# Four batches written out without a loop, attention values from two rounded parts, maxima issued one tile further ahead

### What does this kernel compute?

```python
def _attention(x, W_q, W_k, W_v, W_o):          # b=4, l=512, dm=256, 16 heads of 16
    q = split(x @ W_q.T)
    k = split(x @ W_k.T)
    v = split(x @ W_v.T)
    attn = jax.nn.softmax(scale * jnp.einsum('bnqd,bnkd->bnqk', q, k), axis=-1)
    o = jnp.einsum('bnqk,bnkd->bnqd', attn, v)
    o = o.transpose(0, 2, 1, 3).reshape(b, l, dm)
    return o @ W_o.T

x = _L0_cond_ref(...)   # layer norm plus a conditioned bias
x = _L1_cond_ref(...)   # bottleneck of 128 with weights made from the condition, plus x
x = _L2_cond_ref(...)   # RMS norm, gated GELU of width 1024, 8-bit and ternary rounding, down
# _L3: attention, then a SwiGLU of width 1024
x = x + a_alpha * _attention(_ada_rmsnorm(x, t, attn_gamma_w, attn_beta_w), W_q, W_k, W_v, W_o)
return x + f_alpha * _swiglu(_ada_rmsnorm(x, t, ffn_gamma_w, ffn_beta_w), ...)
```

### What was edited?

The hardware loop over batches 1 and 2 (1 to 3 on GpSimd) becomes a Python loop, so that every batch is written out and every semaphore is waited for against a constant. The weights of the values are split on GpSimd into a rounded part and the rest, in two operations before batch 0, and the values become a `product` of rounded parts: 6 matmuls for each block of tokens instead of 2 float32 ones. The weights of values and output are loaded in two transfers instead of one. GpSimd waits for the values before it stacks the keys of group 1, since these go where the values' input lies. From score tile 8 of group 0 on, the maxima run one tile further ahead, and the maxima of group 1 are turned at score tile 9 of group 0 instead of 8.

```diff
-TURN_MAX = (8, 8, 8)
+TURN_MAX = (9, 8, 8)
...
-            return min(NU, FIRST_MAX + n + min(n, 6) // 2)
+            return min(NU, FIRST_MAX + n + min(n, 8) // 2)
...
-            sp.dma_start(vow[:, :, :], vo_w).then_inc(vow_in, 16)
+            for k in range(2):
+                sp.dma_start(vow[:, k, :].rearrange("p (c d) -> p c d", c=C), vo_w[:, :, D * k:D * k + D]
+                             ).then_inc(vow_in, 16)
...
-            with sp.Fori(1, B - 1) as b:
+            for b in range(1, B - 1):
                 batch(b, False)
             batch(B - 1, True)
...
+            def value_weights():
+
+                pool.wait_ge(d_hyp, 2)
+                pool.wait_ge(vow_in, 16 * 2)
+                pool.sem_inc(keys_free, 1)
+                pool.tensor_copy(v_hi[:, :, :].rearrange("p c d -> p (c d)"), vow[:, 0, :]).then_inc(pool_ready, 1)
+                pool.wait_ge(pool_ready, POOL_READY + 1)
+                pool.sem_inc(keys_free, 1)
+                pool.tensor_tensor(v_lo[:, :, :].rearrange("p c d -> p (c d)"), vow[:, 0, :],
+                                   v_hi[:, :, :].rearrange("p c d -> p (c d)"), ALU.subtract).then_inc(pool_ready, 1)
+
+            value_weights()
...
             def batch(b, first=False):
                 pool.wait_ge(keys_hi_in, b * (2 * 16) + 2 * 16)
                 pool.wait_ge(keys_lo_in, b * 16 + 16)
+                pool.wait_ge(e_v, b * 2 + 2)
                 pool.sem_inc(keys_free, 1)
...
-            with pool.Fori(1, B) as b:
+            for b in range(1, B):
                 batch(b)
...
-            with s.Fori(1, B - 1) as b:
+            for b in range(1, B - 1):
...
-            with v.Fori(1, B - 1) as b:
+            for b in range(1, B - 1):
...
                 if first:
-                    pe.wait_ge(vow_in, 16)
+                    pe.wait_ge(pool_ready, POOL_READY + 2)
                     pe.wait_ge(d_wlo, LATE)

                 def values(h):
                     for t in (2 * h, 2 * h + 1):
-                        for c in range(C):
-                            ins = pe.matmul(bank[5 + h][:, D * (t % 2):D * (t % 2) + D],
-                                            fT[:, c, P * t:P * t + P], vow[:, c, 0:D],
-                                            start=(c == 0), stop=(c == C - 1))
+                        ins = product(bank[5 + h][:, D * (t % 2):D * (t % 2) + D],
+                                      lambda a, c: inp[a][:, c, P * t:P * t + P], lambda a, c: v_w[a][:, c, :], range(C))
                     ins.then_inc(e_v, 1)
...
-            with pe.Fori(1, B - 1) as b:
+            for b in range(1, B - 1):
```

More of the change, by code:

```diff
@@ L96, in build @@
         qkw = [sb(f"qkw_{p}", [P, C, 2 * D], F32R) for p in ("hi", "lo")]
-        vow = sb("vow", [P, C, 2 * D])
+        with nc.sbuf_tensor("v_lo", [P, C, D], F32R) as v_lo:
+            pass
+        vow = sb("vow", [P, 2, C * D])
         ghw = [sb(f"ghw_{p}", [P, C, 2 * HID], F32R) for p in ("hi", "lo")]
@@ L100, in build @@
         downq = sb("downq", [P, FT, D], BF16)
+        with nc.sbuf_tensor("v_hi", [P, C, D], F32R) as v_hi:
+            pass
         hypw = sb("hypw", [P, B, 2 * D])
+        v_w = (v_hi, v_lo)
         alphaw = sb("alphaw", [CND, 2 * D])
@@ L506, in alphas @@
                 pool.tensor_tensor(alpha_ob[:, :], alpha[:, D:2 * D], outb[:, :], ALU.mult).then_inc(p_alpha_ob, 1)
-                if first:
-                    pool.wait_ge(vow_in, 16)
-                pool.tensor_tensor(wo_alpha[:, :, :], vow[:, :, D:2 * D],
+                pool.tensor_tensor(wo_alpha[:, :, :], vow[:, 1, :].rearrange("p (c d) -> p c d", c=C),
                                    alpha[:, 0:D].unsqueeze(1).to_broadcast([P, C, D]), ALU.mult
```

### What does the profiler show before the change?

How to read it: one execution, slowest core, us unless ns; L and a number is a source line. 1 busy time by engine, 2 the same in 40 slices (tenths; PEclk the granted TensorE clock), 3 DMA queues, 4 the chain that set the end, 5 groups by cost and what they waited for, 6 DMA issues and landing times.

```text
span 717.4 us, 10125 instructions
## 1 busy us (share of the span) xinstructions
PE 635.3 (89%) x3495; PEld 424.1 (59%) x3495; DVE 419.2 (58%) x842; ACT 395.4 (55%) x755; POOL 88.8 (12%) x115
## 2 busy tenths in 40 slices
PE   3855898999989999999988899999889999999896
PEld 1412677544458778644477668644478777454585
DVE  0331985687265664977264564977265757872444
ACT  1322768056773565467764375557755484568610
POOL 1003310211000001810000001710000005310000
PEclk9975999999999999999999999999999999999999
DMA  8998630521000004420000004320000005220000
GB/s 257 376 361 271 193 104 30 112 40 30 2 0 1 2 1 95 99 45 3 2 1 3 1 2 107 85 46 2 1 1 0 1 1 112 53 46 2 1 0 31
DMA packets 34484, 45.14 MB, mean 63 GB/s; under 512 B 4736, under 2 KB 27392, under 8 KB 34304
## 3 DMA queue, kind: packets, MB, share of 16 engines
q1 hardware_dynamic: 29728, 31.32, 15.5%
q0 software_dynamic: 3488, 10.49, 5.2%
q10 hardware_dynamic: 1216, 2.66, 1.4%
HBM read 28.45 MB, written 3.15 MB: 44 GB/s over the span
## 4 chain that ended last, share of the span: by engine, by line
PE 60%; DVE 13%; ACT 10%; DMA 8%; issue 6%; SPq 2%; ACTq 1%; DVEq 0%; POOL 0%; POOLq 0%
PE psum L1285 27%; PE psum L1527 8%; PE psum L1516 7%; PE psum L1473 7%; DVE mx L1110 7%; DMA arena<-in_hyp_w 3%; ACT arena L595 2%; DMA early_pieces<-in_hyp_w 2%; PE psum L1366 2%; DMA kst<-split 2%; PE psum L1555 1%; ACT kst L595 1%; ACT act L595 1%; PE psum L1373 1%; PE psum L1539 1%
## 5 line engine op out<-in xcount | busy, mean ns | idle before, releaser
L1110 DVE TENSOR_REDUCE mx<-psum 128x1 f32<-128x512 f32 x256 | 160.3, 683 | 39.5 <-PE psum L1473 39.5
L795 ACT ACTIVATE arena<-psum 128x512 f32<-128x512 f32 x256 | 140.9, 601 | 68.7 <-PE psum L1516 67.5
L1285 PE MATMUL psum<-act,ghw_hi 128*128 128x512 f32 (+1 forms) x288 | 89.5, 376 | 3.1 <-DVE act L921 2.5
L1473 PE MATMUL psum<-kst,qst 96*128 96x512 f32 x192 | 79.5, 438 | 3.3 <-DMA kst<-split 1.6
L1516 PE MATMUL psum<-qst,kst 98*128 98x512 f32 x192 | 77.6, 424 | 1.8 <-ACT arena L795 1.8
L1285 PE MATMUL psum<-upw_hi,kst 128*128 128x512 f32 x256 | 72.4, 404 | 4.7 <-issue 4.2
L444 POOL DMA_DIRECT2D kst<-split x36 | 18.0, 504 | 440.9 <-DMA kst<-split 398.0
L1527 PE MATMUL psum<-arena,vals 128*17 128x512 f32 x512 | 67.4, 598 | 1.4 <-ACT arena L795 1.0
L1285 PEld LDWEIGHTS psum<-act,ghw_hi 128*128 128x128 f32 x288 | 51.9, 188 | 14.9 <-DVE act L921 4.7
L1473 PEld LDWEIGHTS psum<-kst,qst 96*128 96x128 f32 x192 | 35.9, 188 | 41.4 <-DVE mx L1110 32.1
L1285 PEld LDWEIGHTS psum<-upw_hi,kst 128*128 128x128 f32 x256 | 47.1, 191 | 14.9 <-issue 5.3
(11 more groups left out here) (192 smaller groups left out, 1114.8 us busy)
## 6 DMA issues: line engine op xcount, KB each, us to landing
early_pieces<-in_hyp_w SPq DMA_DIRECT2D x17, 512.0 KB, 8.7
arena<-in_hyp_w SPq DMA_DIRECT2D x15, 512.0 KB, 8.5
qst<-split SPq DMA_DIRECT2D x72, 64.0 KB, 3.5
kst<-split POOLq DMA_DIRECT2D x36, 128.0 KB, 3.6
arena<-in_x SPq DMA_DIRECT2D x4, 512.0 KB, 3.5
arena<-in_up_w POOLq DMA_DIRECT2D x8, 256.0 KB, 5.1
arena<-in_gh_w POOLq DMA_DIRECT2D x8, 256.0 KB, 3.3
out_x<-arena SPq DMA_DIRECT2D x8, 256.0 KB, 2.1
```

Source lines behind the costliest of these rows:

```text
L795: s.activation(probs[:, kb % 2, i, :], bank[3 + n % RING], ACT.Exp).then_inc(a_p, 1)
L1110: v.reduce_max(mx[:, g % 2, col:col + 1], bank[u % RING], AX.X).then_inc(d_max, 1)
L1285: ins = pe.matmul(dst, lhs(a, c), rhs(z, c), start=start and n == 0, stop=stop and n == len(terms) - 1, skip_group_check=skip)
L1473: pe.matmul(bank[u % RING], qst[g % 3][0:KROWS, i, P * t:P * t + P], keys_of(g)[0:KROWS, i // 2, :], start=True, stop=True).then_inc(e_max, 1)
```

### How long did it take before?

| | |
|---|---|
| time, median of 3 | 719.21 us (718.97 to 721.35) |
| profiled execution | 719.22 us, its span 717.4 us |
| PE busy | 635.3 us (89%) |
| DVE busy | 419.2 us (58%) |
| ACT busy | 395.4 us (55%) |
| POOL busy | 88.8 us (12%) |
| instructions | 10125 |
| chain that ended last | PE 60%, DVE 13%, ACT 10%, DMA 8%, issue 6% |

### Faster or slower?

Run time went down by 1.6%.

The kernel takes 708.46 us (median of 4, 706.32 to 709.33) where the kernel before takes 719.55 us in the same comparison (718.97 to 721.35). The ratio is 0.9837, with a 95% interval of 0.9808 to 0.9866. In a later comparison beside the experiments the same two kernels gave 705.78 and 718.96 us, ratio 0.9805 (0.9758 to 0.9852). The profiled execution took 708.93 us, its span is 707.1 us.

A forecast was written before the change was run, and what follows sets the result against it. PE was taken to bound the kernel almost everywhere. The terms 5.9 + 0.3 + 1.2 + 2 = 9.4 us off 719.2 us led to a forecast of 710 us, between 707 and 713 us.

The forecast's parts named there:

- The loop: From batch 1's SwiGLU to batch 2: writing out the jump back saves 5.9 us; waits against constants may give 0.3 us.
- The rival: In batches 1 and 2, longer written-out code stalls engines for instructions, three 6 us stalls, about 727 us; chance of slower 0.02.
- The maxima: At the turn, issuing two tiles beyond the group removes most of PE's 1.36 us idling; 0.5 us a batch, 2 us total.
- The values: In the values' first half, 12 float32r matmuls replace 4 float32 ones, saving 0.29 us a batch, 1.2 us in all.
- The operations on GpSimd before batch 0 and its new wait for the values: Two operations before batch 0 and the new wait lie beside a DMA that PE awaits anyway; no time counted.

### Why was the prediction right, and where it was not?

The forecast was 710 us between 707 and 713 us, faster. 708.46 us was measured. The main causes are two: the attention's maxima issued one tile further ahead (7.1 to 7.4 us) and the jump of the hardware loop that is gone (6.4 us with the loop's entry).

That the total came out as forecast is in part luck. Two terms were mis-sized: the maxima gave over 5 us more than was counted, the values 1.2 us less, and this does not cancel. Behind the front part, where the first weights are loaded, the kernel before took 624.31 us and a repeat of the kernel after 610.72 us, 13.6 us less and not 9.4 us. The comparison that the forecast was held against showed 11.1 us; its profiled execution had lost 1.6 us to a lower granted clock in batch 0, which the repeat did not show, and had a front 1.2 us longer than the kernel before. In a later comparison the same two kernels took 718.96 and 705.78 us, 13.2 us apart, and 705.78 us lies outside the range of the forecast.

**The loop: 5.9 us for the jump, and 0.3 us for waits against constants in place of registers. The jump was right and its cause was shown; the 0.3 us lay elsewhere.** The stretch from the SwiGLU of batch 1 to batch 2's first product took 37.34 us across the loop's jump back and 31.2 us in the written-out batches. With the loops alone written out the kernel took 713.51 us against 720.79 us, the stretch took 31.25 us, and 6.5 us were gone behind the front part. Of these 6.1 us are the jump and 0.3 us the entry into the loop, where the same stretch of batch 0 went from 31.54 to 31.22 us; in all other stages together waits against constants changed it by 0.1 us. The jump is dear in two ways. PE stands idle 1.13 and 3.06 us around one matmul. Then the granted clock is 0.65, between its levels of 1.2 and 2.4 GHz, and twelve matmuls take 3.96 us instead of 2.79 us. It was mostly PE's own jump: with the loop written out on PE alone the kernel took 713.75 us and the stretch 31.89 us, although DVE still stood 2.97 us at its jump. What an engine waits for there is not in the records. The two instruction queues moved 7 packets in the stretch with the jump, and 1 packet in the same stretch of batch 2 and, with the loops written out, of batch 1: a jump back brings additional transfers of instructions, which fits a fetch that the engines wait for but does not prove it. The Trainium skill, in "Runtime: NRT & Kernel Launch", section "Instruction fetch mechanics", says that a taken branch whose target is outside the current window of two pages has to fetch the target by DMA before execution goes on. The pauses of 3 us on PE and on DVE agree with that rule.

**The rival, that written-out code would make engines stall for instructions in every batch (put at about 727 us; its own terms, 709.8 us and three times 6 us, give 728). It did not happen.** The three stretches take 31.25, 31.23 and 31.23 us after the change. Behind the front the chain of the kernel after has no piece of "issue" longer than 0.59 us, and the program executes 622 fewer instructions.

**The maxima: 2 us, counted as 0.5 us a batch. Mis-sized; it is 7.1 to 7.4 us, 1.8 us a batch, and so the largest part of the gain.** With the lead and the turn put back alone the kernel took 715.53 us, and attention, from the first maxima matmul to the output's first transpose, took 241.18 us for the four batches instead of 233.79 us. With float32 values and all loops written out in both, the kernel took 713.51 us without the further lead and 705.73 us with it.

The prediction had three things wrong here. It looked at one turn, that of group 1, and there are three in a batch whose maxima DVE has to finish while PE waits. It took the 1.36 us in which the chain runs over DVE for idle time of PE, and PE was idle for 0.66 us of it; the rest were matmuls that could already start. And it discounted most of the gain because DVE is nearly as busy as PE. That holds while the first maxima are issued (DVE 16.85 of 18.56 us in batch 3) but not from the start of the score stage to the third turn, where the waits lie: there DVE was busy 24.92 of 31.77 us, and it idled around the first turn (0.45 us before its last two reductions of group 1, 0.67 us after the turn).

Before the change PE stood idle 0.66 to 0.69 us ahead of each of the three turns in each of the four batches, 8.1 us in 12 waits. After it PE does not wait ahead of the first two turns and waits 0.32 us ahead of the third, 1.3 us in 4 waits. With the maxima put back it is 8.1 us in 12 waits again. These 6.8 us are most of the 7.1 to 7.4 us; the remaining half microsecond was not followed. At the second and third turn DVE had one reduction fewer left: four instead of five behind its copy of the alphas, and one instead of two at the end.

**The values: 1.2 us. Wrong; nothing was gained.** The arithmetic on PE held nearly: 42 float32r matmuls take 5.15 us where the mixed sequence took 5.35 us, so 0.20 and not 0.29 us. Of the missing 0.09 us a little is a wait: PE now reaches the lower part of its input sooner than DVE has written it. In batch 2 of the kernel after, engines in order of time:

```profile
426.93 0.88 DVE L940 TENSOR_TENSOR kst<-arena,kst 128x256 fp32r<-128x256 f32 x2 [2.87 <-ACT arena L614]
...
427.72 0.28 PE L1304 MATMUL psum<-kst,qkw_lo 128*128 128x256 f32 x1
...
427.87 0.62 PE L1304 MATMUL psum<-kst,qkw_hi 128*128 128x256 f32 x3
```

DVE ends at 427.81 us and PE goes on at 427.87 us, some 0.03 us past the usual step of 0.12 us a matmul; the rest was not followed. The step that failed is the next one: that a shorter PE stretch brings the first maxima forward by as much. These wait for the keys' transfer, and its last piece came no earlier. Its span on the chain is 4.63 to 4.90 us after the change (4.56 to 4.75 us in the repeat) and 4.43 to 4.47 us before, and 4.36 to 4.42 us with the float32 values put back into the kernel after. The same is seen without the new maxima: with the loops written out the transfer took 4.49 us in batch 2, and with the new values, their split and GpSimd's new wait on top 4.78 us:

```profile
434.30 0.61 ACT split L703
436.17 4.49 DMA kst<-split
440.79 0.93 PE psum L1473 x3
```

```profile
435.89 0.61 ACT split L722
437.76 4.78 DMA kst<-split
442.68 0.93 PE psum L1490 x3
```

The first three lines are from the kernel before with written-out loops, the second three from the kernel after with the maxima as before. From the last split to the first maxima it is 6.49 and 6.79 us. Part of it shows in the issue: the third piece of the keys is handed to the queue in 0.57 us in the first and 0.73 us in the second, and the queries' transfers on the other queue are issued from 0.60 and 0.44 us ahead of the keys'. That they crowd each other more is argued from this, not shown. With the float32 values put back the kernel took 705.73 us; the kernel after itself took 708.46 us and, in another comparison, 705.78 us. Without the new maxima it was 715.53 us with the new values and 713.51 us with float32 ones. Behind the front the profiled executions of the two kernels took 610.66 and 610.72 us. So this part is worth nothing; a cost of a few tenths in the stage up to the keys is seen, and whether the medians' 0 to 2.7 us are more than scatter stays open.

**The operations on GpSimd before batch 0 and its new wait for the values** were said to be off the path. Nothing contradicts that: the fronts of the four profiled executions with the split are 92.48 to 97.76 us and of the four without it 93.09 to 95.81 us, 94.6 and 94.4 us on average.

### What carries over to other kernels?

Price a hardware loop by its jump back: compare the stretch across the jump with the same stretch in an iteration that has no jump, and count the slower clock behind the pause too. Where PE waits for the last results of a group, list every such wait of an iteration and read its length from PE's own idle time, not from the length of the other engine's piece of the chain. Then ask whether the other engine idles around it; if it does, issuing further ahead gives back more than the two engines' busy shares suggest. A matmul made shorter ahead of a transfer pays only if the transfer then lands earlier: follow the chain to the landing.

### What did the runs show of the hardware beyond that?

One jump back cost PE pauses of 1.13 and 3.06 us, and with PE's loop written out DVE still stood 2.97 us at its own; code written out, some 9,500 instructions in one execution, showed no such pause. In one of the three profiled executions of kernels with the same pause of 1.9 to 2.0 us of PE in batch 0, the granted clock then fell to 0.66 for 5.07 us; in the others (3.49 us and 3.45 us for the same fillers) it did not. So a profile of one execution can show a loss of 1.6 us that the kernel does not have as a rule.
